# Eight-core sandwich layer: statistics aggregated later, and the second residual split in quarter rows between VectorE and ScalarE

### What is the reference?

```python
x = x + layernorm(attention(layernorm(x), Wqkv, Wo))   # 32 heads, one shared K and V, ALiBi, causal
x = x + layernorm(ffn(layernorm(x), k0, s0, k1, s1, k2, s2))

def ffn(x):                      # conn(k, x) = x @ where(k, 1, -1), k is 4096 x 4096
    h = relu(s0 * conn(k0, x)) * 2
    h = relu(s1 * conn(k1, ei(h))) * 2     # ei: features from 3277 on are multiplied by -4
    return s2 * conn(k2, ei(h))
```

### Which lines change?

The aggregation of the statistics of f3 moves from the end of block i - 1 to behind tile 6 of the next f1, and ScalarE's reciprocal root to its group 1; for block 0 the last slice's statistics come behind tile 6 and the aggregation in two parts behind tiles 8 and 13. The second residual is done in 16 quarter rows behind tiles 13, 19, ..., 103 instead of 8 half rows behind tiles 9, 19, ..., 79. The addition of the shift `cc` is taken from VectorE and done by ScalarE: in group p it does the quarters whose tile lies in group p - 1, after its copy for group p. The halves are stored when ScalarE has done their second quarter.

```diff
--- before.py
+++ after.py
@@ -162,6 +162,8 @@
             and kind in (None, x[0])]
     return same.index(use) + 1
 
+
+RES_AT = tuple(13 + 6 * n for n in range(16))
 
 RQ = {}
 for _i in (0, 1):
@@ -454,6 +456,7 @@
     sX1 = sem("sX1")
     sX1S = [[sem("sX1SS0"), sem("sX1SS1")], [sem("sX1SP0"), sem("sX1SP1")]]
     sO2 = sem("sO2")
+    sRes = sem("sRes")
     sOUT = [[sem("sOUTS0"), sem("sOUTS1")], [sem("sOUTP0"), sem("sOUTP1")]]
     sRaw = [sem(f"sRaw{n}") for n in range(2)]
     sMade = sem("sMade")
@@ -1382,21 +1385,17 @@
                     v.drain()
                     v.tensor_tensor(cc[:, :], cm[:, :], c1[:, i, :], ALU.add)
                     v.drain()
-                    for tl in range(4):
+                    for n in range(16):
+                        tl, qr = n // 4, n % 4
                         use = (2, i, tl)
-                        for hf in range(2):
-                            vw.wait_ge(sXL[1][hf], 16 * x_count(use))
-                            lo, hi = hf * 2048, (hf + 1) * 2048
-                            part = row(use)[:, lo:hi]
-                            v.scalar_tensor_tensor(
-                                part, y3tm(tl, lo, hi),
-                                rss[:, tl:tl + 1], part,
-                                ALU.mult, ALU.add)
-                            v.drain()
-                            v.tensor_scalar(xf[:, lo:hi], xf[:, lo:hi],
-                                            cc[:, tl:tl + 1], None, ALU.add
-                                            ).then_inc(sO2, 1)
-                            yield
+                        vw.wait_ge(sXL[1][qr // 2], 16 * x_count(use))
+                        lo, hi = qr * 1024, (qr + 1) * 1024
+                        part = row(use)[:, lo:hi]
+                        v.scalar_tensor_tensor(
+                            part, y3tm(tl, lo, hi),
+                            rss[:, tl:tl + 1], part,
+                            ALU.mult, ALU.add).then_inc(sRes, 1)
+                        yield
 
                 def att_side(P, j):
 
@@ -1541,12 +1540,18 @@
                                        YST[:, n % 3, tt * 256:(tt + 1) * 256])
                     m.then_inc(sStat, 1)
 
-                def whole_stats(st, mv):
+                def whole_stats(st, mv, part=None):
                     v.drain()
-                    for tl in range(mv.shape[1]):
+                    tiles = mv.shape[1]
+                    if part is None:
+                        mine = range(tiles)
+                    else:
+                        mine = range(part * tiles // 2, (part + 1) * tiles // 2)
+                    for tl in mine:
                         m = v.bn_aggr(mv[:, tl, :],
                                       st[:, tl, :, :].rearrange("p a b -> p (a b)"))
-                    m.then_inc(sMv, 1)
+                    if part != 0:
+                        m.then_inc(sMv, 1)
 
                 def v_evac(tl):
                     for r in (1, 3):
@@ -1636,8 +1641,9 @@
                             for _ in range(share(done, 8 * s + q, 128, whole)):
                                 next(work)
                                 done += 1
-                    slice_stats(16 * P + 15)
-                    whole_stats(bny, mvy[:, 8 * P:8 * P + 8, :])
+                    if P == 0:
+                        slice_stats(15)
+                        whole_stats(bny, mvy[:, 0:8, :])
 
                 turns(0, 2 * KEEP * NE_U)
                 slices(0)
@@ -1648,7 +1654,13 @@
                     side = ln2(i - 1) if i else iter(())
                     for m in range(112):
                         hidden(("f1", i), g_base(i), m // 7, m % 7)
-                        if m % 10 == 9:
+                        if m == 6 and i:
+                            whole_stats(bnf, mvf)
+                        if m == 6 and not i:
+                            slice_stats(31)
+                        if m in (8, 13) and not i:
+                            whole_stats(bny, mvy[:, 8:16, :], m // 13)
+                        if m in RES_AT:
                             next(side, None)
                     for _ in side:
                         pass
@@ -1663,8 +1675,6 @@
                             next(side, None)
                     for _ in side:
                         pass
-                    if i < 3:
-                        whole_stats(bnf, mvf)
                 end_slice()
 
             @blk.scalar
@@ -1704,6 +1714,14 @@
                 def rstd_y(P):
                     rstd(("y", P), mvy[:, 8 * P:8 * P + 8, 1],
                          rsy[:, 8 * P:8 * P + 8])
+
+                def result_shift(i, n):
+                    tl, qr = n // 4, n % 4
+                    part = row((2, i, tl))[:, qr * 1024:(qr + 1) * 1024]
+                    sw.wait_ge(sRes, 16 * i + n + 1)
+                    m = s.activation(part, part, AF.Identity, bias=cc[:, tl:tl + 1])
+                    if qr % 2:
+                        m.then_inc(sO2, 1)
 
                 def t_evac(kind, i, tl, quarters=range(4)):
                     L = zrow(kind, i, tl)
@@ -1816,18 +1834,24 @@
                 for P in range(2):
                     turns(P)
                     slices(P)
-                rstd_y(1)
                 y_stored(sw, 32, (0, 2))
-                sw.wait_ge(sStat, 32)
+                sw.wait_ge(sStat, 31)
                 for i in range(NB):
-                    if i:
-                        rstd(("f", i - 1), mvf[:, :, 1], rsf[:, :])
                     for kind in ("f1", "f2"):
                         for p in range(16):
                             q = QB[kind, i] + p
                             sw.wait_ge(sPc, BASE[kind, i] + 7 * p + 1)
                             s.activation(t256(0), half(ROT[q % 3]), AF.Identity
                                          ).then_inc(sM2, 1)
+                            if kind == "f2":
+                                continue
+                            if p == 1 and i:
+                                rstd(("f", i - 1), mvf[:, :, 1], rsf[:, :])
+                            if p == 3 and not i:
+                                rstd_y(1)
+                            for n in range(16 if i else 0):
+                                if RES_AT[n] // 7 + 1 == p:
+                                    result_shift(i - 1, n)
                     if i == 0:
                         y_stored(sw, 32)
                     for m in range(21 if i == 3 else 28):
```

### What did one profiled run look like?

One profiled execution on the slowest core, in us unless ns is written; L12 is line 12 of the kernel. 1 busy time (PEld: TensorE's weight loads), 2 busy tenths in 40 slices (PEclk: granted clock), 3 DMA queues, 4 the chain that ended last, 5 costly groups with the idle time before them and its releaser, 6 DMA issues.

```text
span 4886.0 us, 101527 instructions; the slowest of 8 cores (4864.2 to 4886.0 us)
## 1 busy us (share of the span) xinstructions
PE 4764.4 (98%) x37848; PEld 3451.7 (71%) x38018; DVE 2242.5 (46%) x5110; ACT 1335.7 (27%) x3297; POOL 360.8 (7%) x655
## 2 busy tenths in 40 slices
PE   6999999999999999999999999999999999999998
PEld 4555569987555666788888864888548885488853
DVE  5244443324555444343234446654466444664434
ACT  3555541112888888511100001000010000100001
POOL 1011111111110000111100000000000000000000
PEclk9999999999999999999999999999999999999999
DMA  9465558777876454899755578775677657776566
GB/s 223 84 127 113 106 124 173 158 153 162 183 165 139 95 104 89 184 178 187 125 160 152 151 213 247 220 217 152 209 249 224 212 152 227 236 238 198 152 209 220
DMA packets 412818, 843.82 MB, mean 173 GB/s; under 512 B 37043, under 2 KB 131380, under 8 KB 391604
## 3 DMA queue, kind: packets, MB, share of 16 engines
q1 hardware_dynamic: 318596, 564.11, 38.9%
q0 software_dynamic: 93744, 273.20, 28.2%
HBM read 803.60 MB, written 171.97 MB: 200 GB/s over the span
## 4 chain that ended last, share of the span: by engine, by line
PE 93%; DMA 3%; DVE 2%; issue 1%; ACT 1%; DVEq 1%; SPq 0%; ACTq 0%; POOL 0%; POOLq 0%
PE pb L1063 31%; PE pb L1007 18%; PE pb L963 18%; PE pb L1131 14%; PE pb L878 5%; PE pb L918 4%; DMA ring<-w 1%; PE pb L934 1%; PE pb L1098 1%; PE pb L897 1%; DMA xf<-x 1%; DMA big<-x 1%; PE pb L959 0%; ACT tmp L1729 0%; DMA big<-k 0%
## 5 line engine op out<-in xcount | busy, mean ns | idle before, releaser
L1063 PE MATMUL pb<-big,ring 128*128 128x256 bf16 x14336 | 1571.4, 273 | 12.4 <-ACT tmp L1829 6.9
L1063 PEld LDWEIGHTS pb<-big,ring 128*128 128x128 fp8e4 x14336 | 1402.4, 98 | 181.4 <-issue 17.4
L1729 ACT ACTIVATE tmp<-pb,eb_sb 128x64 bf16<-128x64 f32 (+4 forms) x2720 | 985.8, 440 | 434.1 <-DVE pb L1411 218.3
L963 PE MATMUL pb<-big,ring 128*128 128x512 bf16 x3904 | 1014.4, 379 | 8.2 <-issue 1.2
L1007 PE MATMUL pb<-ring,big 128*128 128x256 bf16 x8192 | 909.7, 273 | 1.9 <-DVE big L1436 1.7
L1007 PEld LDWEIGHTS pb<-ring,big 128*128 128x128 bf16 x8192 | 798.8, 98 | 96.5 <-issue 2.4
L1131 PE MATMUL pb<-ring,big 128*128 128x512 fp8e4 x3360 | 738.6, 380 | 14.0 <-DMA ring<-w 9.5
L1131 PEld LDWEIGHTS pb<-ring,big 128*128 128x128 bf16 x3360 | 326.3, 98 | 403.9 <-issue 24.0
L963 PEld LDWEIGHTS pb<-big,ring 128*128 128x128 bf16 x3904 | 376.9, 98 | 310.3 <-issue 1.6
L878 PEld LDWEIGHTS pb<-Vb,tmp 128*128 128x128 bf16 x4352 | 341.9, 98 | 270.9 <-issue 33.5
L878 PE MATMUL pb<-Vb,tmp 128*128 128x129 bf16 x4352 | 455.4, 220 | 10.9 <-ACT tmp L1729 9.4
(11 more groups left out here) (138 smaller groups left out, 2653.8 us busy)
## 6 DMA issues: line engine op xcount, KB each, us to landing
ring<-w SPq DMA_DIRECT2D x1364, 256.0 KB, 3.1
ring<-wo POOLq DMA_DIRECT2D x256, 256.0 KB, 5.9
ring<-wq POOLq DMA_DIRECT2D x248, 256.0 KB, 5.1
w<-big SPq DMA_DIRECT2D x59, 896.0 KB, 7.3
big<-k SPq DMA_DIRECT2D x96, 512.0 KB, 8.2
w<-xf SPq DMA_DIRECT2D x37, 896.0 KB, 6.3
xf<-x POOLq DMA_DIRECT2D x28, 1024.0 KB, 9.4
xf<-x SPq DMA_DIRECT2D x26, 1024.0 KB, 12.1
```

The costliest lines, as they stand in the source:

```text
L963: m = t.matmul(pb[b][:, :].rearrange("p (t n) -> p t n", t=4), w, xn_moving(i, c), start=(c == 0), stop=(c == 31))
L1063: m = t.matmul(half2(bk), piece8(n)[:, c * 128:(c + 1) * 128], op_moving(src, SLOT_OF[k], c), start=(c == 0 and k in (0, 1, 2, 6)), stop=( ...
L1729: m = s.activation(PT[:, g % NPT, off:off + w], pb[SCORE_BANK[g]][:, off:off + w], AF.Exp, bias=eb[:, col:col + 1], scale=SCALE)
```

### How fast was the old version?

| | |
|---|---|
| time, median of 3 runs | 4945.17 us (4885.39 to 5244.27) |
| profiled execution | 4886.0 us span on the slowest core (4864.2 to 4886.0) |
| TensorE busy | 4764.4 us, 98% |
| VectorE busy | 2242.5 us, 46% |
| ScalarE busy | 1335.7 us, 27% |
| GpSimd busy | 360.8 us, 7% |
| granted TensorE clock | 0.995 to 0.998 on all cores |
| chain that ended last | TensorE 93%, DMA 3%, VectorE 2%, ScalarE 1% |

### What happened to the run time?

Run time went up by 1.0%.

The changed kernel took 4934.66 us in its profiled execution. The ratio to the kernel before is 1.010, with a 95% interval of [1.0082, 1.0118]: slower by 1%, inside 2%. Many executions of both kernels, and so the median before, were lengthened on one die by a lower granted clock; the ratios compare only executions without that.

A forecast was written before the change was run, and what follows sets the result against it. TensorE was taken to bound the FFN stages. Row-change losses of 37 us less 8 gained, plus 29, on the fastest time before, 4885, gave 4914 us; the likeliest was set at 4920, range 4885 to 4985.

The forecast's parts named there:

- the hand-over: Row change in the single buffer: next row's first half loads only after the second half's store is issued; 37 us in all.
- the three places in each of three blocks: Row changes with shift and next request at tiles 36 and 38, 57 and 62, 85 and 86; 12 us per block.
- the postponed shift: ScalarE shifts a quarter only at the next group of seven; at the first row change, 3.5 us remain before the request.
- the sum: 37 us lost at row changes in three token blocks, less about 8 us gained: plus 29 us.
- The 6.7: Microseconds TensorE was to lose at each block's third row change, with the shift at tile 85 and the request at 86.
- the load: Loading the next row takes 10.2 us; with copy and shift (1.4) and store issue (0.54), 12.1 us.
- what TensorE can ride out: First row change: VectorE blocked 8.6 us, its next answer needed after 5.3, 1.2 and 1.0 owed; TensorE loses 5.5.
- Second hand-over: Each block's second row change, shift at tile 57 and next row asked at 62: TensorE loses nothing.
- The gain: About 8 us, from aggregation seven tiles later at the starts of first products and from shorter VectorE turns.
- VectorE's saving: ScalarE's shift takes 24 x 1.29 us off VectorE, which is not the bound.

### Why was the prediction wrong, and where it was right?

The main cause of the 1% is the change of row in the single row buffer, called the hand-over here. ScalarE does the last quarter's shift only in the next group of seven tiles, 5.2 us after VectorE made the quarter in the first case; store and load of the next row wait for that; VectorE waited 77.5 us for nine loads and TensorE lost 55.0 us behind them. With the quarters merely spaced out, so that each row is asked for 12 tiles after the shift, both waits vanished and the kernel took 4861.0 us against 4934.7. With the kernel before given similarly short row changes, three tiles each, and neither quarters nor ScalarE in it, it took 4984.4 us.

- **The mechanism was foreseen.** The prediction named the hand-over, the three places in each of three blocks and the postponed shift. The sign of its sum was right.
- **The forecast contradicted the sum; this step failed.** The sum was plus 29 us on the fastest time before, 4885 us: 4914 us, or a ratio of 1.006, where 1.010 was measured. The likeliest time was then set at 4920 us because the median before was 4945 us. Against that median, 4920 us is a gain of 25 us, and the kernel became slower. The two bases lie 60 us apart, twice the sum; a difference must be added to the same base that it will be compared with. That 4934.7 us lies between 4885 and 4985 us, the range given, says little for the forecast, since such a range holds gains and losses against the median.
- **The hand-overs were mis-sized.** The sum had 37 us for the nine; TensorE lost 55.0. Expected were 5.5, 0 and 6.7 us in each block; measured were 8.5, 4.6 and 8.5 us in block 1, 7.0, 3.9 and 6.9 in block 2, 6.8, 2.5 and 6.3 in block 3. The 6.7 doesn't follow from the terms written down, which give 7.2 (12.1 for shift, store issue and load, less one tile of 1.8, less 5.3 for three tiles, plus 2.2 owed).
- **One term of it was the load.** It was put at 10.2 us, a median over the kernel. From its issue to the end of VectorE's wait it took 12.3, 12.7 and 10.9 us in block 1, 10.8, 12.0 and 9.4 in block 2 and 10.3, 10.6 and 8.8 in block 3, beside the weight stream and the store issued just before it. VectorE's nine waits came to 77.5 us, where the terms of the sum give 67. The Trainium skill, page "DMA: Bandwidth & Descriptors", section "Anatomy of one DMA — SWDGE (gpsimd) path", fits 2.0 us plus the bytes over 436 GB/s, which is an estimate of 4.4 us for this 1 MB; the measurement, 12.3 us at the first hand-over and nearly three times that, decides.
- **Another was what TensorE can ride out.** The prediction let TensorE lose all but 3.1 us of VectorE's wait (three tiles, 5.3, less 2.2 of work owed). Measured, it lost all but 2.3 or 2.4 us at the first and second hand-overs and all but 2.8 us at the third: 10.87 us of waiting made a hole of 8.50, 6.94 made 4.56, 11.23 made 8.47.
- **Second hand-over, missed.** "Nothing is lost" was wrong by 4.6, 3.9 and 2.5 us. The row's third and fourth quarter (places 49 and 55) both fall to ScalarE's group 8, so two shifts stand in a row (ScalarE, then GpSimd's load):

```profile
3178.49 1.14 ACT L1722 ACTIVATE xf<-xf,cc 128x1024 f32<-128x1024 f32 x1
3179.83 1.15 ACT L1722 ACTIVATE xf<-xf,cc 128x1024 f32<-128x1024 f32 x1 [0.20 <-DVE xf L1394]
...
3182.11 0.53 POOL L664 DMA_DIRECT2D xf<-x1sp  x1
```

  VectorE waited 6.9 us, until 3194.76, where the terms of the sum give 3.3. The second shift adds 1.3 us of that, the load, 12.7 us in place of 10.2, 2.5.
- **The clock was left out.** After a hole TensorE first runs on at a lower clock: the granted clock was still 0.50 in the 2 us from 3149, after the first hole, and 0.56 in the 2 us from 3198, after the second. The matmuls of the first and second products are 18.1 us longer in sum than with the rows spaced out (1583.9 against 1565.8), for the same work. With the 55.0 us this gives 73.1 us; the spans differ by 73.8.
- **The gain was right for the aggregation and too small for the rest.** Foreseen were 8 us from the later aggregation and the shorter turns of VectorE together. On the slowest cores the aggregation alone took 10.9 us off the first and second products, and with the quarters well spaced, 17.3 us (1583.8 to 1566.5). On the seven cores that weren't the slowest before, it was 7.0 to 8.8 us and 13.5 to 15.2 us.
- **VectorE's saving was worth little, as said.** It lost 26 us of work. Quarters and ScalarE's shifts, well spaced, shorten the first and second products by 6.4 us beyond the aggregation (1572.9 to 1566.5).

So on the first and second products: 55.0 of stalls and 18.1 of slow matmuls, less the 17.3 gained, makes 55.8 us, which is what their line shows, as it must, since all three are read from such lines. The span grew by less, 47.1 us, mainly because the third products on this core came out 12.8 us shorter.

### What carries over to other kernels?

When work on a single buffer is handed from one engine to another, count the time from the last piece's real completion to the next request, and compare it with issue plus load at the loads' slow end: the receiving engine's place in its own program order can cost more than the work it takes over. Here the shift takes 1.14 us and its place in the order cost 5.2. Pack the pieces of one row together and leave the long gap between rows; with evenly spaced pieces the change of row gets no more than one spacing. An engine with ample idle time can still stop the bound engine, as VectorE did here at 45% busy, once it waits in order behind a transfer.

### What did the runs show of the hardware?

A hole in TensorE's work costs more than its length. TensorE in short windows around the first hole of the changed kernel (window, its length, busy and matmuls, granted clock, DMA share, GB/s):

```profile
3141.00:3143.00 2.00, 0.00 (x0) 0.68 0.93 286
3143.00:3145.00 2.00, 0.00 (x0) 0.50 1.03 293
3145.00:3147.00 2.00, 0.00 (x0) 0.50 0.96 266
3147.00:3149.00 2.00, 0.84 (x5) 0.50 0.99 283
3149.00:3151.00 2.00, 2.00 (x11) 0.50 0.42 175
3151.00:3153.00 2.00, 2.00 (x16) 0.76 0.21 20
3153.00:3155.00 2.00, 2.00 (x21) 1.00 0.35 123
```

The granted clock falls to 0.50, the 1.2 GHz level, while TensorE stands, and stays there after work resumes at 3148.16: 11 matmuls are under way in the 2 us from 3149, against 21 in the 2 us from 3153, where the clock is back at 1.00. Between 3148 and 3151 one takes 418 ns, against 273 ns at the median of the group. The Trainium skill, page "TensorE: Matmul & The Clock Gate", section "What's actually happening", says that the array's clock is gated to half when idle and that activity releases it; these rows agree, 0.50 and then 1.00. The same windows show the DMA engines 93% busy or more from 3141 to 3149, at up to 293 GB/s, while the weight stream and the row's store and load share them; in this stretch the row load took 12.3 us. That the sharing is what made it long is argued, not tested.
